# Pass 0 of a feed-forward kernel: the first products on GpSimd, and orders by table

**Trace summary.** One profiled execution on the slowest core, in us unless ns is written; L12 is line 12 of the kernel. 1 busy time (PEld: TensorE's weight loads), 2 busy tenths in 40 slices (PEclk: granted clock), 3 DMA queues, 4 the chain that ended last, 5 costly groups with the idle time before them and its releaser, 6 DMA issues.

```text
span 513.5 us, 8294 instructions
## 1 busy us (share of the span) xinstructions
PE 492.4 (96%) x2292; PEld 393.4 (77%) x2309; DVE 388.2 (76%) x996; ACT 293.4 (57%) x539; POOL 317.5 (62%) x308
## 2 busy tenths in 40 slices
PE   8887799999999999999999999999999999999995
PEld 3764576888888887887878877887878888888883
DVE  6677457868787687969788788969788779856563
ACT  4654555555555566555765566555765555555552
POOL 6764976757455675556655675556656665656663
PEclk9999799999999999999999999999999999999998
DMA  8431000000000000000000000000000000000000
GB/s 289 112 102 52 27 1 1 0 2 1 1 0 2 0 3 0 3 0 0 0 0 0 0 0 0 0 0 0 0 0 0 22 0 2 0 20 22 1 1 20
DMA packets 9135, 8.77 MB, mean 17 GB/s; under 512 B 1795, under 2 KB 6932, under 8 KB 9108
## 3 DMA queue, kind: packets, MB, share of 16 engines
q1 hardware_dynamic: 8436, 7.99, 5.3%
q10 hardware_dynamic: 672, 0.46, 0.3%
HBM read 7.40 MB, written 1.05 MB: 16 GB/s over the span
## 4 chain that ended last, share of the span: by engine, by line
PE 50%; POOL 24%; issue 17%; DVE 4%; ACT 2%; POOLq 1%; DMA 1%; DVEq 0%; ACTq 0%
POOL hid_lo L412 20%; PE ps L1128 15%; PE ps L1134 14%; PE ps L1133 14%; PE ps L966 1%; PE ps L1047 1%; PE ps L995 1%; POOL route_rstd L370 1%; DMA x_tok<-x_dram 1%; PE ps L1031 1%; PE ps L1005 1%; PE ps L1076 1%; POOL rec_rstd L370 1%; PE ps L1037 1%; POOL rot L377 1%
## 5 line engine op out<-in xcount | busy, mean ns | idle before, releaser
L412 POOL TENSOR_TENSOR hid_lo<-hid_sb,hid_hi 128x512 fp32r<-128x512 f32 x200 | 258.3, 1291 | 177.6 <-ACT hid_hi L558 177.4
L566 ACT ACTIVATE silu_sb<-ps 128x512 f32<-128x512 f32 x200 | 118.7, 593 | 96.8 <-PE ps L1134 93.3
L921 DVE TENSOR_TENSOR act_sb<-ps,silu_sb 128x512 f32<-128x512 f32 x176 | 120.8, 686 | 64.2 <-PE ps L1134 32.2
L558 ACT ACTIVATE hid_hi<-hid_sb 128x512 fp32r<-128x512 f32 x200 | 125.6, 628 | 70.5 <-DVE hid_sb L903 65.5
L903 DVE TENSOR_TENSOR hid_sb<-ps,act_sb 128x512 f32<-128x512 f32 x176 | 120.2, 683 | 8.8 <-PE ps L1149 3.2
L1128 PE MATMUL ps<-xh,gate_proj_hi 128*128 128x512 f32 (+1 forms) x200 | 86.6, 433 | 0.0
L1128 PE MATMUL ps<-xh,up_proj_hi 128*128 128x512 f32 (+1 forms) x200 | 81.9, 410 | 3.1 <-DVE act_sb L921 2.1
L1128 PE MATMUL ps<-hid_hi,down_proj_hi 128*128 128x512 f32 x200 | 79.2, 396 | 2.6 <-POOL hid_lo L412 2.6
L1134 PE MATMUL ps<-xh,up_proj_lo 128*128 128x512 f32 (+1 forms) x200 | 78.6, 393 | 0.0
L1133 PE MATMUL ps<-xl,up_proj_hi 128*128 128x512 f32 (+1 forms) x200 | 78.3, 392 | 0.0
L1133 PE MATMUL ps<-hid_lo,down_proj_hi 128*128 128x512 f32 x200 | 78.2, 391 | 0.0
(11 more groups left out here) (199 smaller groups left out, 518.1 us busy)
## 6 DMA issues: line engine op xcount, KB each, us to landing
stage<-gate_proj_dram SPq DMA_DIRECT2D x5, 320.0 KB, 3.0
stage<-up_proj_dram SPq DMA_DIRECT2D x5, 320.0 KB, 3.3
stage<-down_proj_dram SPq DMA_DIRECT2D x5, 320.0 KB, 3.2
out_dram<-xcur SPq DMA_DIRECT2D x4, 256.0 KB, 2.3
x_tok<-x_dram SPq DMA_DIRECT2D x3, 256.0 KB, 6.2
sin_t<-sin_dram SPq DMA_DIRECT2D x2, 256.0 KB, 4.9
x_tok<-x_dram ACTq DMA_DIRECT2D x1, 256.0 KB, 4.7
cos_t<-cos_dram SPq DMA_DIRECT2D x2, 128.0 KB, 4.3
```

Source lines behind the costliest of these rows:

```text
L412: nc.gpsimd.tensor_tensor(hid_lo[:, u % HBUF, :], hid_sb[:, u % 2, :], hid_hi[:, u % HBUF, :].bitcast(f32), ALU.subtract).then_inc(lo_read ...
L558: nc.scalar.activation(hid_hi[:, u % HBUF, :], hid_sb[:, u % 2, :], ACT.Copy).then_inc(hi_ready, 1)
L566: nc.scalar.activation(silu_sb[:, u % 2, :], bank(PS_G[u % 2]), ACT.Silu).then_inc(silu_ready, 1)
L921: nc.vector.tensor_tensor(dst[:, u % 2, :], bank(PS_U[u % 2]), silu_sb[:, u % 2, :], ALU.mult).then_inc(told, 1)
```

**Old kernel.**

- time, median of 3 runs: 515.99 us (515.86 to 516.79)
- the profiled execution's own time: 515.36 us
- its span: 513.5 us
- TensorE (PE) busy: 492.4 us, 96%
- VectorE (DVE) busy: 388.2 us, 76%
- GpSimd (POOL) busy: 317.5 us, 62%
- ScalarE (ACT) busy: 293.4 us, 57%

**Reference program.**

```python
x = x + linear_attention(layernorm(x))   # relu(rope(q)), relu(rope(k)), vk sums, Wo
x = x + ffn(layernorm(x))
x = x + gated_recurrence(layernorm(x))   # 8 states, scan along the sequence
x = x + ffn(layernorm(x))

def ffn(x):                              # 16 experts, 4 of them chosen per row, I = 176
    topk_idx, topk_w = _gate(x, gate_w, gate_bias)
    combine_w = (one_hot(topk_idx, E) * topk_w[..., None]).sum(1)
    g = einsum('th,eih->tei', x, gate_proj)
    u = einsum('th,eih->tei', x, up_proj)
    act = silu(g) * u
    y = einsum('tei,ehi,te->th', act, down_proj, combine_w)
    sg, su = x @ shared_gate_w.T, x @ shared_up_w.T
    return y + silu(sg) * su @ shared_down_w.T
```

**Patch.** Pass 0 gets functions of its own on ScalarE, VectorE and TensorE. For units 0 to 3 ScalarE copies the up product out of PSUM and GpSimd multiplies it by silu, so that VectorE makes products from unit 4 on, after the whole routing of block 0. The routed products of pass 0 have four buffers. Tables say behind which unit the high parts and the downs of pass 0 stand, and where ScalarE and GpSimd split weight pieces; TensorE waits for a piece of gate, up or down weights each by itself. The combine of block 0 stands at unit 6 and no longer at unit 5, without the four filler matmuls ahead of it. The statistics of block 1's routing are made ahead of pass 0, and the normalised rows of every later routing come from ScalarE and not VectorE. One product of attention's second block writes another PSUM bank, so that it need not wait for the first. At the end of the last pass five downs and not three stand behind the last unit, and the low part of the last unit is made on VectorE, with the two matmuls that don't need it ahead of the one that does.

```diff
+LAST_DOWNS = 5
...
 B_EARLY, B_LATE = (8, 9, 10, 12, 13, 14, 15), (18, 19, 20, 21, 22, 23, 24)
-A_QKV, A_ROT = {2: (3, 6, 7, 8), 3: (11, 12, 13, 14)}, {2: (5, 6, 7, 8), 3: (11, 12, 13, 14)}
-A_TURN, A_KV = {2: 9, 3: 16}, {2: 10, 3: 17}
-PIECE_AT = (0, 1, 2, 3, 3, 8, 9, 15, 16)
-FIRST_C = HALF_AT[0] + 3
-CAUGHT_UP = FIRST_C + 5
-LATE, LATE_RANK, LATE_STATS, LATE_SHIFT, LATE_Z = 2, 1, 4, 6, 7
+A_QKV, A_TURN, A_KV = {2: (6, 7, 8, 9), 3: (12, 13, 14, 15)}, {2: 10, 3: 16}, {2: 11, 3: 17}
+A_ROT = {2: (2, 3, 4, 5), 3: (11, 12, 13, 14)}
+SPLIT = 6
+PIECE_HI_AT, PIECE_LO_AT = (0, 0, 2, 3, 3, 3, 14, 15, 16), (0, 1, 7, 9, 10, 15, 16, 17, 18)
+POOL_PRODUCTS = 4
+FIRST_C = 6
+FIRST_HIDS = {0: (), 1: (0,), 2: (1,), 3: (), 4: (), 5: (), 6: (2,), 7: (3,), 8: (4,), 9: (5, 6), 10: (7,), 11: (8, 9), 12: (10, 11)}
+FIRST_DOWNS = {0: (), 1: (), 2: (), 3: (), 4: (), 5: (0,), 6: (1,), 7: (), 8: (2,), 9: (3,), 10: (4,), 11: (5, 6), 12: (7,),
+               13: (8, 9), 14: (10, 11)}
+LATE, LATE_RANK, LATE_STATS, LATE_RSTD, LATE_SHIFT, LATE_Z = 2, 1, -1, 1, 7, 7
 M_TURN, M_SUM, M_STATS, M_MV, M_POW, M_Z, M_TURN_Z, M_OUT = 1, 2, 4, 5, 6, 8, 11, 12
 M_GATE, M_SIG, M_G, M_SCAN, M_MIX, M_X = 13, 14, 15, (17, 18), 21, 22
 F_FOLD, F_OUT = 17, 18
...
         den_banks, att_banks = (PS_B, 4), (PS_A, 5)
         def qkv_bank(a, t):
-            return (2, 3, PS_A, PS_B)[t] if a < 2 else PS_A
+            return (2, 3, PS_A, PS_B)[t] if a < 2 else PS_B if (a, t) == (2, 1) else PS_A
...
+        def first_hids(u):
+            return FIRST_HIDS.get(u, (u - 1,))
+
+        def first_downs(u):
+            return FIRST_DOWNS.get(u, (u - LAG,))
+
+        first_acts = (act_sb[:, 0, :], act_sb[:, 1, :], z[:, :, :].rearrange("p t d -> p (t d)"), yT[:, :])
+
+        def first_act(u):
+
...
+        def first_product(u):
+
+            return hid_sb[:, u % 2, :] if u in SHARED_AT else first_act(u)
+
+        def first_act_freed(u):
+
+            return u - len(first_acts) + 1
...
             def attention(a):
                 for t in range(BT):
-                    yield A_ROT[a][t] - 1
+                    yield A_ROT[a][t]
                     rotate(a, t)
             def route(r, late=False):
-                yield LATE_STATS if late else R_POW
+                yield LATE_RSTD if late else R_POW
                 rstd(route_ln, r)
             def recur(m):
                 yield M_POW
...
-            def ffn(p, sides):
-                for u in range(UNITS):
+            def product(u):
+                pool.wait_ge(silu_ready, u + 1)
+                pool.wait_ge(u_copied, u + 1)
+                dst, told = first_product(u), hid_ready if u in SHARED_AT else act_ready
+                nc.gpsimd.tensor_tensor(dst, dst, silu_sb[:, u % 2, :], ALU.mult).then_inc(told, 1)
+
+            def ffn(p, sides, units=UNITS):
+                for u in range(units):
                     pool.wait_ge(hi_ready, p * UNITS + u + 1)
                     nc.gpsimd.tensor_tensor(hid_lo[:, u % HBUF, :], hid_sb[:, u % 2, :],
                                             hid_hi[:, u % HBUF, :].bitcast(f32), ALU.subtract).then_inc(lo_ready, 1)
             pool.wait_ge(route_ln.z_ready, BT)
             weight_lo(4)
             weight_lo(5)
-            ffn(0, [started(pieces(weight_lo)), started(route(1, late=True)), started(attention(2)), started(attention(3))])
+            weight_lo(6)
+            for u in range(POOL_PRODUCTS):
+                product(u)
+            ffn(0, [started(route(1, late=True)), started(pieces(weight_lo, PIECE_LO_AT, SPLIT + 1)), started(attention(2)), started(attention(3))])
             ffn(1, [started(route(2))])
             with pool.Fori(2, LAST_REC + 1) as p:
                 ffn(p, [started(route(p + 1)), started(recur(p - 2))])
             ffn(FFN_BLOCKS - 2, [started(route(FFN_BLOCKS - 1))])
-            ffn(FFN_BLOCKS - 1, [])
+            ffn(FFN_BLOCKS - 1, [], units=UNITS - 1)
         @block.scalar
...
             def attention(a):
                 for t in range(BT):
-                    yield A_ROT[a][t]
+                    yield A_QKV[a][t]
                     if t:
                         keep_rotated(a, t - 1)
                     take_values(a, t)
-                yield A_ROT[a][BT - 1] + 1
+                yield A_QKV[a][BT - 1] + 1
                 keep_rotated(a, BT - 1)
                 yield A_TURN[a]
                 queries(a)
...
             def route(r, slot, first=False, late=False):
-                if late:
-                    yield LATE_Z
-                    act.wait_ge(zr_shift_ready, 1)
-                    act.wait_ge(route_ln.rstd_ready, r + 1)
-                    for t in range(BT):
-                        nc.scalar.activation(zr[:, t, :], x_tok[:, slot * BT + t, :], ACT.Identity, bias=zr_shift[:, t:t + 1],
-                                             scale=route_ln.of(route_ln.rstd, r)[:, t:t + 1]).then_inc(route_ln.z_ready, 1)
+                if not first:
+                    for half in range(2):
+                        yield (LATE_Z if late else R_Z + 1) + half
+                        act.wait_ge(zr_shift_ready, r)
+                        act.wait_ge(route_ln.rstd_ready, r + 1)
+                        for t in range(half * BT // 2, (half + 1) * BT // 2):
+                            nc.scalar.activation(zr[:, t, :], x_tok[:, ds(slot * BT + t, 1), :].rearrange("p t d -> p (t d)"),
+                                                 ACT.Identity, bias=zr_shift[:, t:t + 1],
+                                                 scale=route_ln.of(route_ln.rstd, r)[:, t:t + 1]).then_inc(route_ln.z_ready, 1)
                 yield R_OUT + late * LATE
...
-            def ffn(p, sides, first=None):
+            def first_ffn(sides, r0):
+                for u in range(UNITS):
+                    act.wait_ge(g_ready, u + 1)
+                    if u >= 2:
+                        act.wait_ge(*product_done(0, u))
+                    nc.scalar.activation(silu_sb[:, u % 2, :], bank(PS_G[u % 2]), ACT.Silu).then_inc(silu_ready, 1)
+                    if u < POOL_PRODUCTS:
+                        act.wait_ge(u_ready, u + 1)
+                        nc.scalar.activation(first_product(u), bank(PS_U[u % 2]), ACT.Copy).then_inc(u_copied, 1)
+                    if u == FIRST_C:
+                        beside([r0], UNITS)
+                    for v in first_hids(u):
+                        hid_high(0, v, True)
+                    beside(sides, u)
+                hid_high(0, UNITS - 1, True)
+
+            def ffn(p, sides):
                 for u in range(UNITS):
                     act.wait_ge(g_ready, p * UNITS + u + 1)
-                    if not first or u >= 2:
-                        act.wait_ge(*product_done(p, u))
+                    act.wait_ge(*product_done(p, u))
                     nc.scalar.activation(silu_sb[:, u % 2, :], bank(PS_G[u % 2]), ACT.Silu).then_inc(silu_ready, 1)
-                    if first and u == FIRST_C:
-                        beside([first], UNITS)
-                        for v in range(HALF_AT[0], u - 1):
-                            hid_high(p, v, first)
-                    if u >= 1 and not (first and HALF_AT[0] < u < FIRST_C):
-                        hid_high(p, u - 1, first)
+                    if u >= 1:
+                        hid_high(p, u - 1, False)
                     beside(sides, u)
-                hid_high(p, UNITS - 1, first)
+                hid_high(p, UNITS - 1, False)
             nc.scalar.dma_start(w_qkv[:, :], A["w_qkv"]).then_inc(qkv_loaded, 16)
             nc.scalar.dma_start(x_tok[:, BT:2 * BT, :], A["x"].rearrange("(b t p) d -> b p t d", p=P, t=BT)[1])\
...
+            beside([r0], R_OUT)
+            weight_hi(6)
             beside([r0], R_SCORE)
-            ffn(0, [started(pieces(weight_hi)), started(route(1, 1, late=True)), started(attention(2)), started(attention(3)),
-                    started(attend(2, B_LATE))], first=r0)
+            first_ffn([started(pieces(weight_hi, PIECE_HI_AT, SPLIT + 1)), started(route(1, 1, late=True)), started(attention(2)),
+                       started(attention(3)), started(attend(2, B_LATE))], r0)
             ffn(1, [started(leave(1, False)), started(route(2, 2)), started(attend(3, B_EARLY))])
             act.wait_ge(folded, FOLDED)
             with act.Fori(2, LAST_REC + 1) as p:
...
                 norm_stats(route_ln, r, tile_of(b))
-                yield LATE_STATS + 1 if late else R_MV
+                yield LATE_STATS if late else R_MV
                 norm_mv(route_ln, r)
-                if late:
-                    yield LATE_SHIFT
+                if not first:
+                    yield LATE_SHIFT if late else R_Z
                     dve.wait_ge(route_ln.rstd_ready, r + 1)
                     nc.vector.scalar_tensor_tensor(out=zr_shift[:, :], in0=route_ln.of(route_ln.mv, r)[:, :, 0], scalar=-1.0,
...
-            def hid(p, u, first):
+            def hid(p, u, first=False):
```

(170 more changed lines are left out.)

**Forecast.** TensorE was taken as the bound, busy 492.4 of 513.5 us, so gains had to come from pass 0 and the tail. 8 us from pass 0 and 1 us from the tail made 9 us: 507.0 us, range 503.0 to 511.5.

**Outcome.** Faster: a run takes 2.4% less time than it did.

The changed kernel takes 504.24 us (503.03 to 505.38), the kernel before took 516.39 us in the same comparison; the ratio is 0.9762, 95% interval 0.9727 to 0.9796. The profiled execution took 505.38 us, its span is 503.6 us against 513.5.

What follows compares the result with a forecast made beforehand.

Steps and rivals of the forecast that it cites:

- 11 us to win in pass 0, 8 of them taken: Pass 0: TensorE's idle time and low clock leave about 11 us to win, of which 8 us were forecast.
- The low clock: TensorE from 45 to 60 us: about 2 us lost in one 5 us stretch, perhaps 3 us more in the ten before.
- Taking four products from VectorE brings routing forward by 2.7 us: Pass 0: VectorE sheds four products of 0.68 us each, bringing routing forward by about 2.7 us.
- Two more units before the combine: Pass 0: two more units run ahead of the combine and fill waiting time; no separate size given.
- Weight splits leave the crowded stretch: Pass 0: weight splits leave GpSimd's stretch from 50 to 60 us, busy 5.00 and 4.92 of 5 us; no separate gain.
- Tail 1 us: Kernel's end: last low part falls from GpSimd's 1.28 to VectorE's about 0.68 us, two matmuls hide behind it: 1 us.
- Early copies and pieces on ScalarE as the risk: Pass 0: they delay early silus, TensorE idles some 3 us more, clock stays low, 518 us; slower given 0.07.

**Why the prediction was right.**

The prediction was 507.0 us, with 8 us from pass 0 (shorter waits of TensorE, and less time at its low clock) and 1 us from the tail. The main cause of the 12.2 us (516.39 to 504.24 us) is pass 0, which is 6.96 us shorter in the traces (79.73 to 72.77 us), out of 9.95 us between their spans. The traced executions lie nearer to each other than the medians: 515.36 us is 1.0 under the one, 505.38 us 1.1 over the other.

In pass 0 it is the stretch between the combine of block 0 and unit 12: it took 30.56 us and takes 20.53 us, of which 4.6 us come back behind it. TensorE's waits there, 6.4 us (1.28, 1.90, 2.43, 0.76), fell to 2.0 us (0.32, 1.72), and its granted clock, 0.89 over the stretch, is 1.00. No single part of the change makes the 6.96 us. Undone alone, the later place of GpSimd's weight pieces costs 2.7 us of pass 0 (the kernel took 507.71 us), the PSUM bank with the early statistics 2.6 (507.45 us), the later combine with its step by step catch-up 2.05 (506.81 us), and the four products on GpSimd 0.8 (504.61 us). Their sum is 8.2, more than 6.96, so they overlap: the pieces alone, put late in the kernel before, gave 3.8 us. All four traces have the fall of the clock, between 80 and 90 us, that pass 0 of the changed kernel still has, so they compare like with like.

The link between them is the order in each queue, as the kernel before shows. VectorE, in its timeline (the bracket is the idle time ahead and what ended it):

```profile
57.58 0.41 DVE L719 SCALAR_TENSOR_TENSOR zr_shift<-route_mv,route_rstd 128x4 f32<-128x4 f32 x1 [4.13 <-POOL route_rstd L370]
57.91 0.41 DVE L655 TENSOR_TENSOR rot_a<-ps,cos_t 128x256 f32<-128x256 f32 x1
```

and GpSimd:

```profile
52.01 1.56 POOL L385 TENSOR_TENSOR gate_proj_lo<-stage,gate_proj_hi 128x640 fp32r<-128x640 f32 x1
53.52 1.55 POOL L385 TENSOR_TENSOR up_proj_lo<-stage,up_proj_hi 128x640 fp32r<-128x640 f32 x1
55.02 1.29 POOL L412 TENSOR_TENSOR hid_lo<-hid_sb,hid_hi 128x512 fp32r<-128x512 f32 x1
56.25 0.21 POOL L368 TENSOR_TENSOR route_vpe<-route_mv,ln_eps 128x4 f32<-128x4 f32 x1
56.54 1.01 POOL L370 TENSOR_TENSOR route_rstd<-route_vpe,neg_half 128x4 f32<-128x4 f32 x1
57.52 0.45 POOL L377 TENSOR_TENSOR rot<-rot_a,rot_b 128x128 f32<-128x128 f32 x1
57.93 0.45 POOL L379 TENSOR_TENSOR rot<-rot_a,rot_b 128x128 f32<-128x128 f32 x1
```

and ScalarE:

```profile
58.41 0.51 ACT L461 ACTIVATE qk<-rot,attn_rstd 128x256 f32<-128x256 f32 x1 [4.90 <-POOL rot L379]
58.83 0.35 ACT L456 ACTIVATE v_pad<-ps,attn_rstd 128x128 f32<-128x128 f32 x1
```

GpSimd made block 1's inverse deviations (route_rstd) behind weight pieces, and two things stood behind these. VectorE waited 4.13 us for them, with the rotation of the next 128 rows next in its queue. ScalarE waited 4.90 us for GpSimd's own part of the rotation of the 128 rows before, which came later still in GpSimd's queue. ScalarE takes attention values (v_pad) only behind both, and TensorE waited 2.43 us for these, until 59.23. Pieces and statistics each lengthen this chain, and with either back in the changed kernel a wait of 2.4 to 2.5 us returned. The Trainium skill, PSUM — Partial Sum Buffer, Engine vs sequencer instructions, says that the queues of ScalarE, VectorE and GpSimd are strict FIFO; the trace agrees, with those 4.13 us in which the rotation, whose matmul had run at 52.24 us, did not pass the operation that waited.

Point by point:

- *11 us to win in pass 0, 8 of them taken.* Right in kind and a little high: 6.96 us. TensorE's idle time in pass 0 fell from 9.65 to 6.12 us, which is 3.5 us. The low clock was put at 5 us and was worth less: 14 matmuls ran at the low level, 0.43 us apart and not 0.23, which is 14 x 0.20 = 2.8 us, and only about half of it was won, since one such stretch is left. The other 2 us lie in the matmuls' own steps; the filler matmuls ahead of the combine, which are gone, make 0.65 us of it (three of the four are in the trace), the rest was not taken apart.
- *Taking four products from VectorE brings routing forward by 2.7 us.* Right in direction, too large. With the products back on VectorE the last part of the combine weights was ready 12.31 us after the start of the pass and not 10.44, so the four products are worth 1.87 us of routing, and only 0.8 us of pass 0 (504.61 us). Against the kernel before (11.65 us) routing is 1.2 us earlier: its steps take 1.4 us less, since only three of the four products stood among them (from 34.29, 36.65 and 39.56 us; the fourth came behind, from 42.68 us) and these had in part filled gaps between dependent steps, and the statistics ahead of them cost 0.2 us, by the trace with bank and statistics back (10.25 us).
- *Two more units before the combine.* Wrong by one: TensorE runs seven units ahead of it and not six. With combine and catch-up back as they were, pass 0 took 2.05 us longer.
- *Weight splits leave the crowded stretch.* Right, and one of the three large parts, as measured above.
- *Tail 1 us.* Right: 1.30 us from the start of pass 7 to the end, with one wait of 0.20 us for a low part and not two of 0.52 and 0.72.
- *Left out:* passes 3 to 5 gave 2.26 us in the traces compared, which the sum had nothing for. In the kernel before a pair of row normalisations on VectorE took 1.67 and not 0.59 us there, because GpSimd's low part came between, and TensorE waited 0.47 us in each pass. The change takes these rows from VectorE. Given back to it (504.01 us), they took 0.58 or 0.59 us in all four loop passes and the passes kept their 56.83 us; the kernel before with only its weight pieces put late (509.62 us) had short passes too. So the short passes don't need the move of the rows. Whether chance in an execution or what pass 0 hands on decides is not shown. The kernel before took 513.95 us in one comparison and 516.39 and 516.78 us in two others, which would fit three such passes (2.26 us), but no trace shows it, and the first and the last of these ran on different chips. Without the 2.26 us the time would be 506.5 us, nearer to the forecast, so luck here did not make the prediction right.
- *Early copies and pieces on ScalarE as the risk.* TensorE did wait 0.85 us for a silu and 0.98 us for the first low part, but the waits up to the combine fell from 2.53 to 2.10 us (0.36, 0.70, 0.78, 0.69 to 0.85, 0.98, 0.27), and the clock stayed at 1.00 there.

What pass 0 still loses: 3.7 of its 6.12 us of idle time are the two waits for rotated rows, 1.72 and 1.97 us. Behind the second the clock fell to 0.75 from 80 to 85 us in the trace of the changed kernel; in that of the kernel whose later normalised rows are back on VectorE (504.01 us), where pass 0 is the same, TensorE waited 1.99 us at the same place and the clock stayed at 1.00, and pass 0 took 71.42 and not 72.77 us. So this fall costs some 1.35 us, and a wait of this length may or may not bring it. The four executions of the changed kernel took 505.38 and 505.19 us at mean clocks of 0.995 and 0.994, and 503.03 and 503.29 us at 0.998 and 0.999, which would fit executions with the fall and without; only the first was traced.

**What to carry to other kernels.**

Where one engine waits often in a stretch, follow the wait back through every queue it passes, and ask in each what stands ahead of the instruction that is needed: here weight pieces of 1.55 us each on GpSimd ended, by way of VectorE and ScalarE, in a wait of 2.4 us on TensorE. Undo the parts of a change one at a time before one is called the cause: the one that gave this change its name was worth 0.8 us, and three that only move work to other places in a queue, or to another bank, were worth 2 to 2.7 us each. When the long passes of a loop differ from the short ones by the same amount, compare the timelines of the two, and undo the part that seems to matter, before the change is given credit for it.

**What the runs showed of the hardware.**

Two of VectorE's operations from SBUF to SBUF were held up by GpSimd's, the shift of normalised rows (zr_shift) and the rows themselves (zr). In the changed kernel the first, on 128x4 elements, which took 0.16 us with GpSimd idle (in the run with the bank and block 1's statistics put back, 507.45 us), took 1.26 us:

```profile
49.41 1.28 POOL L444 TENSOR_TENSOR hid_lo<-hid_sb,hid_hi 128x512 fp32r<-128x512 f32 x1 [0.17 <-ACT hid_hi L595]
49.45 1.26 DVE L769 SCALAR_TENSOR_TENSOR zr_shift<-route_mv,route_rstd 128x4 f32<-128x4 f32 x1
```

It ended at 50.71 us, 0.02 after GpSimd's. Not every operation of VectorE was: products with one operand in PSUM took 0.63 to 0.69 us throughout the kernel before, and its statistics of 128x128 rows in SBUF 0.27 to 0.29 us each, with GpSimd at work and without. The Trainium skill, SBUF — State Buffer, Who interferes with whom, says that a VectorE instruction with two SBUF inputs, or in a 2-port mode, and a GpSimd instruction that reads SBUF contend for a port pair, that whoever issues first has it for the whole instruction and that the other "fully blocks". The traces agree that either side can be the one held up: 1.26 for 0.16 us and 1.67 for 0.59 us on VectorE, 1.44 for 1.29 us on GpSimd. They don't show what decides it: in the long pair and in the short one VectorE's second operation starts 0.05 us ahead of GpSimd's (237.88 and 237.93, 181.04 and 181.09 us).
